# Sorting work moved beside the first weight table, the record scatter in three parts, look-ups placed ahead of sums

## The edit

Order b's places are found in two halves, with the running rank in PSUM, and the record arithmetic, order b's places, order a's begin and the first 18 steps of the scatter share one block with the first weight table. The other 46 steps of the scatter are split in 18 beside the count pass and 28 beside the second weight table. In passes with look-ups, TensorE takes the look-up of the next step ahead of the sums of this one, and waits there only for the first VectorE operation on the values of the step before. The attention pass keeps its weights in another PSUM bank.

```diff
-BESIDE_COUNT = 42
+EARLY_COUNT = 18
+BESIDE_COUNT = 18
+PAUSE = 8
...
                 def look_up(s):
                     offsets = load_blocks(nc, ENG.PE, own_row, s.g, 1 if ow == 1 else WIDE)
                     pe.wait_ge(turned_out, s.g * 2 + 2)
-                    wait_positive(pe, weighed, s.g * KW)
+                    wait_positive(pe, weighed, (s.g - 1) * KW + 1)
...
                 def step(s):
                     if looks and not s.last(1, NG):
                         transposes(s.next())
+                        look_up(s.next())
                     sum_up(s)
-                    if looks and not s.last(1, NG):
-                        look_up(s.next())
...
+    for half in range(2):
+        at = slice(half * EH, (half + 1) * EH)
+        n = 4 - half
+        before = k.now
+        with dve.Fori(0, NB) as b:
+            dve.wait_ge(k.sem, b * n + before)
+            dve.tensor_scalar(t["is_b"][:, 0:EH], key[:, at], c["iota"][0:EP, bass.ds(b, 1)], None, ALU.is_equal).then_inc(k.sem, 1)
+            dve.wait_ge(k.sem, b * n + (before + 1))
+            dve.tensor_tensor_scan(rank, t["ones_p"].broadcast_to([EP, EH]), t["is_b"][:, 0:EH], t["base"][0:EP, bass.ds(b, 1)],
+                                   ALU.mult, ALU.add).then_inc(k.sem, 1)
+            dve.wait_ge(k.sem, b * n + (before + 2))
+            dve.sem_inc(turn, 1)
+            if half == 0:
+
+                dve.tensor_copy(t["base"][0:EP, bass.ds(b, 1)], rank[:, EH - 1:EH]).then_inc(k.sem, 1)
+            dve.copy_predicated(place[:, at], t["is_b"][:, 0:EH].bitcast(U16), rank).then_inc(k.sem, 1)
+        k.up(n * NB)
+        finish(at)
...
                     with nc.Block() as block:
                         @block.gpsimd
                         def _(pool):
+                            pool.iota(t["order"][:, :], [[1, EPAD]], base=0, channel_multiplier=0,
+                                      allow_small_or_imprecise_dtypes=True).then_inc(m["ordered"], 1)
                             pool_y(pool)
+                            begin["pool"](pool)
+                            pool.wait_ge(rec["filled"], TT * 4 // pad_b.shape[1] * 16)
+                            pool_s(pool)
...
                         @block.scalar
                         def _(act):
+                            rec["act"](act)
                             act_y(act)
+
+                            act.wait_ge(m["placed"], 1)
+                            stage_s(act)
                         @block.tensor
                         def _(pe):
-                            pe_b(pe, pe_y)
+                            pe_y(pe, PAUSE, pe_prefix)
+                            pe_blocks(pe)
+                            begin["pe"](pe)
                         @block.vector
                         def _(dve):
+                            rec["fields"](dve)
+                            dve.wait_ge(rec["done"], rec["steps"])
+                            dve.wait_ge(m["ordered"], 1)
                             dve_b(dve)
+                            begin["dve"](dve)
                 signals.clear()
+                order_a_by_scatter(nc, c, t, key_a, spare[0:EP, 0:EC], rec_a, lin_a, unsorted, before_row, start_row)
+                read_items(nc, c, t, lin_a, item, rec_a, tiles_a)
...
-                stage_s, pool_s = scatter_records(nc, moving, "move_b0", rec_b, place_b.bitcast(I32), order_b, 0, BESIDE_COUNT)
+                stage_s, pool_s = scatter_records(nc, moving, "move_b1", rec_b, place_b.bitcast(I32), order_b, EARLY_COUNT, BESIDE_COUNT)
...
-                stage_s, pool_s = scatter_records(nc, second, "move_b1", rec_b, place_b.bitcast(I32), order_b,
-                                                  BESIDE_COUNT, EC // SC - BESIDE_COUNT)
+                stage_s, pool_s = scatter_records(nc, second, "move_b2", rec_b, place_b.bitcast(I32), order_b,
+                                                  EARLY_COUNT + BESIDE_COUNT, EC // SC - EARLY_COUNT - BESIDE_COUNT)
```

More of the change, by code:

```diff
@@ L130, in over_pairs @@
         body(Step(g, g % 2, g // 2))
-    with eng.Fori(1, pairs // 2 - 1) as i:
-        body(Step(i * 2 + 1, 1, i))
-        body(Step(i * 2 + 2, 0, i + 1))
+    spans = [(1, pairs // 2 - 1)] if pause is None else [(1, at), (at, pairs // 2 - 1)]
+    for k, (low, high) in enumerate(spans):
+        if k == 1:
+            pause(eng)
+        with eng.Fori(low, high) as i:
+            body(Step(i * 2 + 1, 1, i))
+            body(Step(i * 2 + 2, 0, i + 1))
     for g in range(pairs - 2, pairs):
@@ L204, in edge_pass @@
             turned = ps("turned", [P, G, P])
-            found = ps("found", [P, 2, 512])
+            halves = 1 if ow == 1 else 2
+            found = ps("found", [P, halves, 512])
             prod = sb("prod", [P, G, R])
@@ L209, in edge_pass @@
             kinds = [sb(f"kinds{s}", [P, G, R], mdt) for s in range(2)]
[L211 to L217, removed]
+        held = ps("held", [P, 512])
+        numbers, weights = held[:, 0:P], [held[:, P:P + G]]
+        if kind == "typed_again":
+            weights = [ps(f"weights{s}", [P, 512])[:, 0:G] for s in range(2)]
         numbered = sem("numbered")
@@ L267, in _ @@
             def _(act):
-                if kind != "attention":
-                    nc.scalar.copy(numbers, c["iota"][:, :]).then_inc(numbered, 1)
+                nc.scalar.copy(numbers, c["iota"][:, :]).then_inc(numbered, 1)
                 if beside is not None:
@@ L482, in _ @@
                 dve.wait_ge(cleared, 2)
-                if kind != "attention":
-                    dve.wait_ge(numbered, 1)
+                dve.wait_ge(numbered, 1)
                 make_masks(Step(0, 0, 0))
@@ L487, in _, with normalize @@
                 add_sums(Step(NG - 1, 1, NG // 2 - 1))
-def normalize(nc, name, x, h, tmp):
+def normalize(nc, name, x, h, tmp, beside=None):
     halves = (slice(0, NB // 2), slice(NB // 2, NB))
@@ L504, in normalize, with _ @@
         with nc.Block() as block:
+            if beside is not None:
+                @block.sync
+                def _(sp):
+                    beside["sp"](sp)
             @block.scalar
@@ L514, in _ @@
             def _(dve):
+                if beside is not None:
+                    beside["dve"](dve)
                 dve.tensor_reduce(stat[:, 0, :], x, AX.X, ALU.add).then_inc(done, 1)
@@ L713, in pe_program @@
         transposes(Step(0, 0, 0))
-        over_pairs(pe, step)
+        over_pairs(pe, step, at, pause)
     def act_program(act, feed=None):
@@ L771, in _ @@
                 sp.wait_ge(stored, 32)
[L777 to L850, removed]
-                done_all()
-                dve.tensor_copy(key_b[:, :], n_i[:, :]).then_inc(done, n.up())
-                dve.tensor_tensor(rb[:, :, 3], s_i[:, :], d_i[:, :], ALU.not_equal).then_inc(done, n.up())
-                done_all()
-                dve.tensor_tensor(w1[:, :], w1[:, :], rb[:, :, 3], ALU.mult).then_inc(done, n.up())
-                done_all()
-                dve.wait_ge(exps, 2)
-                dve.scalar_tensor_tensor(out=w2[:, :], in0=w2[:, :], scalar=0.0, in1=neg[:, :],
-                                         op0=ALU.max, op1=ALU.add).then_inc(done, n.up())
-                done_all()
-                dve.tensor_tensor(rb[:, :, 2], w1[:, :], w2[:, :], ALU.mult).then_inc(done, n.up())
-            @block.scalar
-            def _(act):
-                act.wait_ge(done, 4)
-                nc.scalar.activation(neg[:, :], neg[:, :], ACT.Exp).then_inc(exps, 1)
-                act.wait_ge(exps, 1)
-                nc.scalar.activation(neg[:, :], neg[:, :], ACT.Ln, bias=1.0).then_inc(exps, 1)
@@ new lines, in make_records, with pads, loads, fields @@
+def make_records(nc, c, e, src, dst, etype, ew, ew2, deg_coeff, rec_a, rec_b, key_a, key_b, falls, pad_b, order_b):
+    s_i, d_i, t_i, n_i, w1, w2, neg, dc, after = e
+    loaded, done, exps, padded, filled = (signals.new(f"rec_{n}") for n in ("loaded", "done", "exps", "padded", "filled"))
+    ra, rb = rec_a[0:EP, 0:EC, :], rec_b[0:EP, 0:EC, :]
+    n = Count()
+    STEPS = 22
+    last = EP - 1
+    def pads(dve):
+        for to, value in ((s_i, NB * P), (d_i, NB * P), (t_i, 0), (w1, 0.0), (w2, 0.0)):
+            dve.memset(to[EP - 32:EP, EL:EC], value).then_inc(padded, 1)
+    def loads(sp):
+        sp.wait_ge(padded, 5)
+        for to, of in ((s_i, src), (d_i, dst), (t_i, etype), (w1, ew), (w2, ew2)):
+            for a, b in ((0, 112), (112, last)):
+                sp.dma_start(to[a:b, :], of[a * EC:b * EC].rearrange("(p c) -> p c", c=EC)).then_inc(loaded, 16)
+            sp.dma_start(to[last:EP, 0:EL], of[last * EC:E].rearrange("(a c) -> a c", a=1)).then_inc(loaded, 16)
+        sp.dma_start(dc[:, :], cast_rows(deg_coeff.rearrange("(a d) -> a d", a=1), P)).then_inc(loaded, 16)
+        with nc.allow_non_contiguous_dma(reason="one value of each partition, once"):
```

(235 more changed lines are left out.)

184 lines of the change are left out of this document (32 added, 152 removed).

## The program it belongs to

```python
edge_index = jnp.stack([src, dst])
h = jnp.maximum(_layernorm(x), 0.0)
x = x + _L0_gnn_ref(h, edge_index, edge_type_65, ...)   # 2 relational layers: mean over (dst, type), 65 weights
h = jnp.maximum(_layernorm(x), 0.0)
x = x + _L1_gnn_ref(h, edge_index, ...)   # cosine of the two ends, weights * Wc summed over row = src
h = jnp.maximum(_layernorm(x), 0.0)
x = x + _L2_gnn_ref(h, ..., edge_index)   # attention: exp(leaky_relu(s_src[src] + s_dst[dst])), summed over src
h = jnp.maximum(_layernorm(x), 0.0)
x = x + _L3_gnn_ref(h, edge_index, ...)   # two propagations with degree norm, then a 64x64 weight
```

## Where the time went without the edit

| | |
|---|---|
| median of 3 runs | 18029.24 us (18026.53 to 18029.74) |
| profiled execution | 18040.32 us, span 18038.5 us |
| busy: PE, DVE, ACT, POOL | 9880.0, 6313.0, 2092.7, 12402.6 us |
| DVE, 1800 to 1900 us (count pass) | busy 99.16 us |
| DVE, places for order b, one of 98 blocks: compare, scan, copy | 653, 3684, 2113 ns |
| DVE, counting one order: 98 operations | 1946 ns each |
| PE, 300 to 600 us, and 700 to 800 us (y0) | busy 28.64 us in all, and 92.77 us |
| TensorE's granted clock in the typed, cosine and attention passes | 0.50 to 0.51 |
| gathers, 2800 to 5000 us (typed pass, 8 a step) | 1706 |
| gathers, 9000 to 10000 us (cosine pass) | 723 |
| gathers, 11500 to 11700 us (attention pass) | 150 |

### Profiler output for the unedited kernel

The page is one execution under the profiler, slowest core; times in us unless marked ns, Lnnn a source line. Parts: engine busy times, 40 slices in busy tenths (PEclk is TensorE's granted clock), DMA queues, the critical chain, the costliest instruction groups (busy, mean ns, idle before and its releaser), DMA issues. The chain is left out here.

```text
span 18038.5 us, 186705 instructions
## 1 busy us (share of the span) xinstructions
PE 9880.0 (55%) x47025; PEld 8908.2 (49%) x47573; DVE 6313.0 (35%) x8580; ACT 2092.7 (12%) x4600; POOL 12402.6 (69%) x12590
## 2 busy tenths in 40 slices
PE   0484106888878333334777776888843333333333
PEld 0233005888843333334777776888843333333333
DVE  6999204444420222224444443222231111211111
ACT  0360000111146000001111111111100000000000
POOL 0487776777767777773666665777757777677775
PEclk9795555555579555555555555555555555555555
DMA  1480001111168111112111121111131111211111
GB/s 46 175 303 2 2 2 19 26 26 26 26 207 298 31 26 26 26 26 43 25 25 25 25 24 27 26 26 26 26 27 27 27 27 27 32 27 27 27 27 28
DMA packets 788010, 854.94 MB, mean 47 GB/s; under 512 B 329788, under 2 KB 617212, under 8 KB 787708
## 3 DMA queue, kind: packets, MB, share of 16 engines
q0 software_dynamic: 392288, 368.31, 12.6%
q1 hardware_dynamic: 395676, 486.09, 8.3%
HBM read 395.97 MB, written 457.57 MB: 47 GB/s over the span
## 5 line engine op out<-in xcount | busy, mean ns | idle before, releaser
L256 POOL DMA_INDIRECT prop_rows<-node_table,prop_index x3520 | 3358.7, 954 | 1290.1 <-issue 1123.9
L256 POOL DMA_INDIRECT typed_rows<-typed_table,typed_index x3520 | 3358.8, 954 | 1203.5 <-issue 1121.9
L357 PE MATMUL prop_sums<-prop_rows,prop_mask 128*128 128x64 f32 x7040 | 1545.5, 414 | 1572.8 <-issue 1410.6
L256 POOL DMA_INDIRECT cosine_rows<-node_table,cosine_index x1760 | 1679.4, 954 | 977.1 <-issue 497.5
L256 POOL DMA_INDIRECT attention_rows<-node_table,attention_index x1760 | 1776.3, 1009 | 692.2 <-issue 552.9
L357 PE MATMUL typed_sums<-typed_msg,typed_mask 128*128 128x64 f32 x7040 | 1526.4, 410 | 1009.7 <-issue 701.4
L1236 POOL DMA_INDIRECT order_b<-move_b_what,move_b_at x1664 | 1617.8, 972 | 667.0 <-issue 506.5
L384 DVE TENSOR_TENSOR prop_mask<-rec_a,prop_held 128x1024 f32<-128x1024 f32 x440 | 537.1, 1221 | 3646.9 <-PE prop_sums L357 3646.8
L357 PEld LDWEIGHTS prop_sums<-prop_rows,prop_mask 128*128 128x128 f32 x7040 | 1582.5, 330 | 13.1
L357 PEld LDWEIGHTS typed_sums<-typed_msg,typed_mask 128*128 128x128 f32 x7040 | 1563.9, 327 | 12.8
L348 PEld LDWEIGHTS prop_sums<-prop_zeros 128*128 128x128 bf16 x440 | 45.8, 104 | 2996.3 <-issue 2996.3
(11 more groups left out here) (309 smaller groups left out, 16893.1 us busy)
## 6 DMA issues: line engine op xcount, KB each, us to landing
typed_table<-y_buf SPq DMA_DIRECT2D x442, 448.0 KB, 3.2
typed_table<-spare SPq DMA_DIRECT2D x440, 448.0 KB
typed_rows<-typed_table,typed_index POOLq DMA_INDIRECT x3520, 2.4
prop_rows<-node_table,prop_index POOLq DMA_INDIRECT x3520, 2.5
cosine_rows<-node_table,cosine_index POOLq DMA_INDIRECT x1760
attention_rows<-node_table,attention_index POOLq DMA_INDIRECT x1760, 2.5
order_b<-move_b_what,move_b_at POOLq DMA_INDIRECT x1664, 2.1
node_table<-tab SPq DMA_DIRECT2D x8, 1666.0 KB, 18.5
```

The source lines that it names most:

```text
L256: pool.indirect_dma_start(rows[s.slot][:, j, :], None, table, bass.IndirectOffsetOnAxis(ap=index[s.slot][:, j:j + 1], axis=0),).then_inc(g ...
L357: mm = pe.matmul(sums[s.slot][:, bass.ds(regions[j], aw)], mask[s.slot][:, j, :], what, start=False, stop=(j == G - 1), skip_group_check=True)
```

## Forecast, written ahead of the run

The look-up passes were taken as bound by a serial ring through two mask buffers, outweighing the earlier typed pass: 18029 - 640 + 197 + 540 + 155 + 270 = 18551 us. Predicted 18550 us, range 18300 to 18760.

## Timing with the edit

Slower: a run takes 1.5% more time than it did.

The changed kernel took 18290.38 us (18289.27 to 18294.87, 4 runs) beside 18028.17 us before: a ratio of 1.0146, 95% interval 1.0128 to 1.0164. It is 262 us slower, 1.5%. The profiled executions have spans of 18287.9 and 18038.5 us, 249 us apart.

A forecast was written before the change was run, and what follows sets the result against it.

The forecast's parts named there:

- the gathers' pace: GpSimd's gathers in the passes without look-ups: no term in the sum, so no change was priced.
- the start of the typed pass: Sorting and scatter before the typed pass: its first mask was to come about 640 us earlier.
- the three passes: Typed, cosine and attention passes: the reordered look-ups were to add 540, 155 and 270 us.
- the six scatter steps: Scatter beside the second weight table: six more steps of 26 there were to cost about 197 us.
- the ring: Each step of the look-up passes: sums, masks, transposes, copies, look-up, next sums in series, 12.5 us; 11.8 without the types' compare.
- The other side: All three look-up passes: masks ahead, look-ups hidden behind weighing, GpSimd's 10.05 us pace, about 17240 us; faster given 0.1.

## Review

### Why the forecast had the direction right and the time too high

**Main cause, forecast and confirmed.** The change is slower because TensorE now takes the look-up of step g+1 ahead of the sums of step g while there are still two mask buffers. The masks of a step wait for the sums two steps back, so sums, masks, transposes, ScalarE's copies, look-up and the next sums became one ring of 12.4 us in the typed pass, where a step had taken about 10.04 us at GpSimd's gather pace. The typed, cosine and attention passes grew by 482, 139 and 245 us. With this order alone undone the kernel took 17443.86 us instead of 18290.38; the changed edge pass, which holds this order, put alone into the kernel before made that 846 us slower; and with four mask buffers in the typed and attention passes, the order kept, the time was 17440.91 us, with typed steps of 9.95 us again. So in these two passes the missing buffers cost, not the order; the cosine pass was run with two buffers only.

**The time missed.** 18551 us was summed, 18300 to 18760 given, 18290 measured: just under the range, and the loss was half of the 522 us forecast. That is 2.9% slower forecast and 1.5% measured. Two terms of the sum were mis-sized and a third, the gathers' pace, was put at nothing; all three erred in the same direction, so nothing cancelled. Against the 249 us between the spans, the start of the typed pass gives 96 us of the miss, the three passes 99, the gathers' pace 57; the six scatter steps (6) and the stretches between the passes (13) are the rest. The steps that failed:

- *The start of the typed pass, forecast 640 us earlier, came 736 earlier.* The count pass was to begin 125 us later than before and began 63 later; its stage was to shrink by 775 us and shrank by 799. The first block had been priced as ending with the early scatter: the first weight table was to start some 500 us earlier than before and end near 870, and 593 us of scatter to follow. The table started at 117 us (663 before, so 546 earlier) and took 616 us instead of 668, 12.6 us for each of its 49 pairs instead of 13.6. It ended at about 733, the scatter at 1353, and VectorE, with its last count to 1367 and its last operation to 1399, set the end of the block.

  Before, GpSimd's feed set the table's pace, and VectorE slowed that feed: a GpSimd copy ran as long as the scan beside it (timeline of the kernel before; over all 49 copies the median is 3.69 us):

```profile
904.41 3.68 DVE L914 TENSOR_TENSOR_SCAN acc<-acc,sort_base 128x1664 f32<-128x1664 bf16 x1 [0.24 <-DVE acc L912]
...
904.49 3.69 POOL L1267 COPY y_pair<-y_pair 128x128 bf16<-128x128 bf16 x1 [0.17 <-POOL y_pair L1265]
```

  In the kernel after the same copy takes 0.366 us on average, 0.294 beside the places; the scan's ones and rank lie in PSUM there, and the work goes in halves (its group of lines, to 1500 us):

```profile
L1289 POOL COPY y_pair<-y_pair 128x128 bf16<-128x128 bf16 x49 | 17.9, 366 | 8.2 <-POOL y_pair L1287 8.2
```

  The Trainium skill, in "SBUF — State Buffer", section "Who interferes with whom", says that a VectorE instruction with two SBUF inputs contends with a GpSimd instruction that reads SBUF, and that the shared pair of ports is an exclusive lock. The trace agrees: 3.69 us beside a scan of 3.68 with both inputs in SBUF, 0.294 on average beside the places with one input of the scan in PSUM.

  With rank and ones in SBUF again and the halves kept, these copies took 1.02 us on average beside the places, and still the table ended near 733 us. Here are 100 us of the table beside the places before, in that run, and after: busy us (instructions) of PE, its weight loads, VectorE, ScalarE and GpSimd, then the granted clock, the DMA share and GB/s:

```profile
900.00:1000.00 100.00, 84.08 (x456) 39.32 (x457) 92.55 (x44) 64.92 (x78) 91.77 (x51) 0.97 0.87 316
```
```profile
500.00:600.00 100.00, 99.02 (x539) 46.44 (x537) 89.60 (x101) 77.58 (x93) 53.82 (x57) 1.00 1.03 370
```
```profile
500.00:600.00 100.00, 98.96 (x540) 46.53 (x539) 89.48 (x102) 77.73 (x93) 19.22 (x56) 1.00 1.03 370
```

  GpSimd was 92% busy before and TensorE waited; with halves it was 54 or 19% busy and TensorE 99% in both, so the feed no longer set the pace, and the PSUM operands are shown not to have been needed for the early end. What did it is argued, not run alone: scans half as long (1.95 us) block a copy for less, and the places begin only at 355 us, while before they ran beside the whole table. What the PSUM operands do keep off the path is the scatter: with rank and ones in SBUF its issues beside the places took 1.64 us at the median instead of 0.96, it ended at 1482 us instead of 1353, and the typed pass began 88 us later, as much as the kernel lost.
- *The passes were to lose 540 + 155 + 270 = 965 us and lost 866.* The mechanism was right, the ring was oversized: summed as 12.5 us, it measures 12.39 from one compare to the next in the typed pass. The term that was too large is the one from the transposes to the second copy's end, 2.75 us in the sum and 2.58 in the step (4010.81 to 4013.39); masks (1.98), look-up (3.67), sums with their clearing (3.92) and the handover to the look-up (0.24) came within 0.04 of theirs. Over whole passes the steps are 2707 / 220 = 12.3 us, where 12.5 was used, and 11.7 in the cosine and attention passes, where 11.8 was. The cosine pass was also priced from 11.1 us a step before, where 2429 / 220 is 11.04; that error went the other way. The granted clock was 0.50 in these passes, as before (0.50 to 0.51), the lower of TensorE's two levels (1.2 GHz), and took no part.
- *The gathers' pace was taken as unchanged.* In the passes without look-ups GpSimd's gathers set the pace, and each issue took 943 ns instead of 954: 57 us less over the second typed pass, the propagations and the ends, which fits 5280 issues of 11 ns less. The kernel before with the changed edge pass alone kept 954, the kernels with the moved sort have 943 or 944; the cause is open.

**What held.** Moving 18 of the scatter's steps into the first block and 6 behind shortened the count pass's stage about as forecast: first mask to the typed pass's first mask 651 us instead of 1450, 799 us less. The six steps more beside the second table were priced at 197 us and cost 191. All of the change but the look-ups' new place gained 578.5 us.

**The other side.** It was held possible that the look-ups hide behind the weighing and the passes run at GpSimd's pace, near 17240 us. That needs masks ahead of the ring; with four buffers it came true in the typed and attention passes (9.95 and 2215 / 220 = 10.07 us a step), and the time was 17441 us, with the cosine pass left at two buffers (2572 us).

### What to carry to other kernels

Before an operation is moved ahead on an engine, follow the buffers round the ring once: here the move took away the only work that TensorE had while VectorE refilled the mask buffer, and a count of engine busy times would not have shown it. Work ahead needs buffers for the steps that it runs ahead; with four masks the same order was as fast as the old one or faster (typed 2202 against 2205 us, attention 2215 against 2317), and three were not tried. And work taken off the tail of a stage is priced by what its new neighbours do to it, a GpSimd operation beside VectorE above all.

### What was not expected of the hardware

GpSimd's indirect DMA issues, not only its copies, stretched here when VectorE worked on two SBUF inputs: with the scan's ones and rank back in SBUF an issue that began inside a scan took 2.33 us instead of 0.95. The attention pass shows a milder case: before, with the mask's two inputs in SBUF, its gathers took 1009 ns on average, and after, with the numbers read from PSUM, 943. They took 954 in the kernel before with the changed edge pass alone, so 11 of these 66 ns belong to the shift of all gathers; with the look-ups behind the sums again they stayed at 943, so their order is not the cause. The groups of the attention gathers, before and then after:

```profile
L256 POOL DMA_INDIRECT attention_rows<-node_table,attention_index x1760 | 1776.3, 1009 | 692.2 <-issue 552.9
```
```profile
L260 POOL DMA_INDIRECT attention_rows<-node_table,attention_index x1760 | 1660.3, 943 | 1048.9 <-issue 500.6
```
